# Chunk scores ahead of the side step of each pair, and the maxima's transfers ahead of those of keys and y

**Profiler page.** One profiled execution on the slowest core, in us unless ns is written; L12 is line 12 of the kernel. 1 busy time (PEld: TensorE's weight loads), 2 busy tenths in 40 slices (PEclk: granted clock), 3 DMA queues, 4 the chain that ended last, 5 costly groups with the idle time before them and its releaser, 6 DMA issues.

```text
span 1274.0 us, 41173 instructions
## 1 busy us (share of the span) xinstructions
PE 1039.8 (82%) x17952; PEld 501.6 (39%) x17952; DVE 906.8 (71%) x1760; ACT 798.8 (63%) x882; POOL 450.1 (35%) x411
## 2 busy tenths in 40 slices
PE   2588878888887888878888788888878888788896
PEld 1234334343443434335343353434434343343434
DVE  8767686776777667686666867767777686867772
ACT  1358566674756657566575666757576585666764
POOL 4353251514415143250532506234162433515121
PEclk9699999999999999989989999998999899999999
DMA  1853647345274452645426464462745435373440
GB/s 53 163 105 70 125 83 149 72 96 100 61 151 87 95 94 63 139 87 108 96 56 131 87 120 85 86 121 67 150 87 106 94 73 126 79 139 68 92 86 11
DMA packets 114172, 122.96 MB, mean 97 GB/s; under 512 B 19053, under 2 KB 80877, under 8 KB 113886
## 3 DMA queue, kind: packets, MB, share of 16 engines
q1 hardware_dynamic: 113994, 120.33, 46.9%
HBM read 10.24 MB, written 4.19 MB: 11 GB/s over the span
## 4 chain that ended last, share of the span: by engine, by line
DVE 41%; PE 32%; SPq 10%; POOL 6%; issue 5%; ACT 4%; DMA 2%; DVEq 0%; ACTq 0%; POOLq 0%
DVE mx L681 17%; DVE gated L704 8%; SPq L315 5%; ACT arena L534 4%; SPq L323 3%; PE c_bank L927 3%; PE u_bank L956 3%; PE u_bank L844 3%; PE ring L940 3%; PE s_bank L883 3%; PE ring L905 3%; PE u_bank L850 2%; DVE v_dg L671 2%; DMA q_st<-m_parts 2%; DVE xn L606 2%
## 5 line engine op out<-in xcount | busy, mean ns | idle before, releaser
L549 ACT ACTIVATE arena<-ring 128x1024 f32<-128x1024 f32 x512 | 498.1, 1021 | 368.1 <-PE ring L905 368.0
L455 POOL TENSOR_TENSOR gated<-gated 128x512 f32<-128x512 f32 x128 | 174.2, 1361 | 592.5 <-DVE gated L704 591.3
L905 PE MATMUL ring<-t_st,w_st 99*32 99x512 bf16 x4096 | 279.4, 388 | 0.0
L534 ACT ACTIVATE arena<-ring 128x1024 f32<-128x1024 f32 (+1 forms) x256 | 218.0, 927 | 59.8 <-PE ring L940 59.6
L681 DVE TENSOR_REDUCE mx<-s_bank 128x1 f32<-128x512 f32 (+1 forms) x256 | 159.1, 622 | 100.3 <-PE s_bank L883 97.0
L905 PEld LDWEIGHTS ring<-t_st,w_st 99*32 99x32 bf16 x4096 | 113.2, 98 | 197.7 <-issue 117.4
L681 DVE TENSOR_REDUCE mx<-c_bank 128x2 f32<-128x384 f32 (+1 forms) x384 | 165.6, 459 | 0.0
L940 PE MATMUL ring<-q_st,k_st 64*64 64x64 bf16 (+2 forms) x4096 | 98.3, 218 | 68.5 <-DMA q_st<-m_parts 35.4
L917 PE MATMUL g_bank<-arena,weights 128*32 128x512 f32 x1024 | 144.3, 637 | 0.0
L917 PE MATMUL u_bank<-arena,weights 128*32 128x512 f32 x1024 | 138.1, 612 | 0.0
L940 PEld LDWEIGHTS ring<-q_st,k_st 64*64 64x64 bf16 x4096 | 68.0, 108 | 138.7 <-ACT arena L534 80.3
(11 more groups left out here) (115 smaller groups left out, 1336.8 us busy)
## 6 DMA issues: line engine op xcount, KB each, us to landing
gated<-gates SPq DMA_DIRECT2D x256, 256.0 KB, 5.4
t_st<-t_parts SPq DMA_DIRECT2D x96, 128.0 KB, 4.7
q_st<-q_parts SPq DMA_DIRECT2D x96, 128.0 KB
k_st<-k_parts SPq DMA_DIRECT2D x96, 128.0 KB, 2.5
xt<-in_x SPq DMA_DIRECT2D x16, 256.0 KB, 4.8
y<-in_x SPq DMA_DIRECT2D x16, 256.0 KB, 3.0
out<-y SPq DMA_DIRECT2D x16, 256.0 KB, 5.6
q_st<-m_parts SPq DMA_DIRECT2D x192, 4.0 KB, 2.3
```

The source lines that it names most:

```text
L455: nc.gpsimd.tensor_tensor(gated[:, 2 * j, :], gated[:, 2 * j, :], gated[:, 2 * j + 1, :], ALU.add).then_inc(halves_added, 1)
L534: nc.scalar.activation(prob_half[g // 4][:, g % 4, at:at + UNIT_WIDTH[n]], src, ACT.Exp).then_inc(prob_ready, 1)
L549: nc.scalar.activation(hid[:, gi % G_RING, :, :], ring[:, gi % 2, :, :], ACT.Gelu).then_inc(hid_ready, 1)
L905: ins = mm(ring[32 * q:32 * (q + 1), gi % 2, a, :], w1_st[:, t * P + 32 * q:t * P + 32 * (q + 1)], t_st[p][:, h, :], start=True, stop=True)
```

**Old kernel.**

| | before |
|---|---|
| time, median of 3 runs | 1273.54 us (1269.55 to 1276.46) |
| profiled execution: its time, its span | 1276.1 us, 1274.0 us |
| TensorE busy | 1039.8 us (82%) |
| VectorE busy | 906.8 us (71%) |
| ScalarE busy | 798.8 us (63%) |
| GpSimd busy | 450.1 us (35%) |
| chain that ended last | VectorE 41%, TensorE 32%, transfer queue 10%, GpSimd 6%, ScalarE 4% |

**Task.**

```python
xn = layernorm(x)
# attention: 16 heads of 8; query block 0 sees all 512 keys, each other block of 64 sees its neighbours
att = einsum(q_block, k_window) * scale
o   = softmax(att) @ v_window            # then @ Wo + bo
# experts: 8 heads of 16, 16 experts with 64 hidden units, the best two by softmax weight
t    = xn @ Wm + bm
hmid = gelu(t @ W1[e] + b1[e]);  eo = hmid @ W2[e] + b2[e]
comb = sum over the top two of gate[e] * eo[e]      # then @ Wo + bo
return x + attention(xn) + experts(xn)
```

**Patch.** In each pair the four chunk scores are made ahead of the side step on TensorE, and the maxima are taken ahead of the evacuation of the side step on VectorE; the list that numbers the uses of the banks follows. On the transfer queue the second half of the maxima goes out before the keys' parts and y of the same batch; both were ahead of it.

```diff
@@ uses_of_gelu
     for i in range(PAIRS):
+        order += [("ch", 2 * i), ("ch", 2 * i + 1)]
         if i in beside:
             order.append(beside[i])
-        order += [("ch", 2 * i), ("ch", 2 * i + 1)]
@@ transfer queue
-            def softmax_phase(p, more):
+            def softmax_phase(b, p, more):
                 uses.phase(uses_of_softmax(more))
                 place_max(1, p)
+                if more:
+                    restack_k(1 - p)
+                load_y(b)
                 if more:
                     spread_gates()
@@ transfer queue, gelu_phase
                 place_max(0, p)
                 if early:
                     restack_q(1 - p)
-                    restack_k(1 - p)
-                load_y(b)
@@ transfer queue, body
-                softmax_phase(p, more)
+                softmax_phase(b, p, more)
@@ VectorE, gelu_phase
                 for i in range(PAIRS):
+                    take_max(2 * i)
+                    take_max(2 * i + 1)
                     if with_out and i == TURN_O0:
                         normalise_o(0)
...
                     if early and i == LOGITS:
                         take_logits()
-                    take_max(2 * i)
-                    take_max(2 * i + 1)
@@ TensorE, gelu_phase
                     hidden(2 * i, p)
-                    beside(i, with_out, early)
                     if with_out and i == 0:
                         attend(1, ATTEND_AT[i])
...
                     score_chunks(i, p)
+                    beside(i, with_out, early)
```

**Effect.** Faster: a run takes 8.2% less time than it did.

| | before | with the change |
|---|---|---|
| time, median | 1275.0 us (1269.55 to 1277.25, 4 runs) | 1169.86 us (1164.72 to 1175.17, 4 runs) |
| ratio, with 95% interval | | 0.918 (0.913 to 0.924) |
| span of the profiled execution | 1274.0 us | 1165.2 us |

What follows compares the result with a forecast made beforehand. It expected tensor work to bound each pair, not the full alternation of VectorE and TensorE. 4.3 us (gelu) and 2.4 us (transfers) made 6.7 us per batch, 100 us over 15 batches, discounted to about 85: 1188 us, range 1150 to 1235.

Steps and rivals of the forecast that it cites:

- the overlap: Gelu-phase pairs: scores ahead of the projection let VectorE take maxima while it runs; up to 1.11 us leaves the chain.
- the 8 us: Gelu phase: TensorE, busy 41.90 of 49.90 us, sets a floor, so 8 us is the most that can go.
- The gelu term: Gelu phase, new order within pairs: half of what could go, about 4.3 us per batch, as an estimate.
- The price of 1.11 us: Pair that makes t: up to 1.11 us leaves the chain; nine such pairs, at most about 10 us.
- The transfer term: Fifth head group's scores: their wait for the maxima's transfers goes, 2.4 us per batch, 35.4 us in 15 batches.
- The discount: Combination behind the fifth group still waits for the last gated halves; gain cut from 100 to about 85 us.
- undiscounted sum of 100 us: Whole kernel: 6.7 us per batch over 15 batches, before the cut to about 85 us.
- The slower case: Side product 0.3 us later behind the chunks, VectorE idles, late keys delay the next phase: about 1290 us; chance slower 0.04.

**Why the prediction was right, and where its terms were off.**

The prediction said 1188 us (1150 to 1235), faster with a chance of 0.90. The change made the kernel faster, 1169.86 us, ratio 0.918 (0.913 to 0.924).

**The main cause.** In the pairs of the gelu phase, TensorE's side step (a projection or transpose) waited for VectorE's last gating, and VectorE's maxima waited for the scores behind that side step, so that the two engines took turns. With the scores ahead on TensorE and the maxima ahead on VectorE, the maxima run while the side step does. Shown by undoing parts: with this order alone the kernel took 1190.21 us (0.932), 87 us less by the ratio, and its gelu phase fell from 56.3 to 50.9 us per batch. VectorE's waits for six side results fell from 134.1 to 20.2 us under the whole change. The clock is not the cause: gelu phases during which the granted clock of TensorE stayed at its upper level, 2.4 GHz, took 56.09 us before and 50.21 us after (means, first and last phase left out), and those during which it fell once 56.89 and 51.80 us.

**Both orders are needed.** With TensorE's order alone the kernel took 1272.62 us (0.995), since the score banks then came free late behind the evacuations (TensorE's wait for them rose from 9.1 to 81.8 us); with VectorE's alone 1298.37 us (1.016), since its maxima had no scores yet (its wait for them rose from 97.0 to 237.3 us). The prediction named the overlap, which needs both, and did not say what each is worth. The expectation that TensorE's order would win 30 us on the three pairs whose side result ScalarE takes was wrong: it won 6.

**The new floor.** The prediction held that TensorE's work would bound the pairs afterwards, and that at most the 8 us could go in which it was idle in a gelu phase. In the pair of t, the distance from one projection to the next fell from 3.95 to 3.21 us, and the whole of it is TensorE's work back to back. In one gelu phase TensorE's idle time fell from 8.0 to 3.1 us. When 109.2 us of VectorE's work was left out (part of the maxima), the kernel before gained 61.5 us, and the changed kernel 24.8 us. Of the 24.8 us some 17 are the work (an estimate: 16 phases, each 1.0 to 1.1 us shorter at like clock); the rest goes with a clock that fell less often. From the first to the last of the nine side steps in a row (the fifth to the thirteenth pair) the changed kernel took 27.52 us, and 27.42 us with that work left out. So the work left out no longer sets the pace there. TensorE is not free of VectorE even so: ahead of the logits it waits for a gating to free their bank, 40.3 us in 15 batches before and 26.8 us after.

**The gelu term was too small.** The prediction took half of what could go, 4.3 us per batch (half of its 8 us would be 4.0), and measured were 5.8 us (56.31 to 50.55 us, mean of 16 phases). Halving was the step that failed: it came from no row. The price of 1.11 us for each of nine pairs, 10 us in all, was too high. The eight distances between the nine side steps shrank by 4.9 us together (32.40 to 27.52 us), and unevenly: by 1.37 us behind the values, 0.74 behind t, and 0.16 behind xn and behind q, whose results ScalarE takes. For the pair of t, TensorE's pieces after add up to the new distance: 1.06 us projection, 0.99 second matmul, 0.87 hidden, 0.28 scores, 3.20 us in all.

**The transfer term was too large.** The prediction booked 2.4 us per batch, the whole wait for the maxima before the fifth head group, as if nothing else stood behind it. With the maxima's transfers ahead TensorE still waits 1.1 us at the same place in each batch, for ScalarE's exponentials, so that at most some 1.26 of the 2.36 us could go. In two batches of the kernel before, where that wait was 1.10 and 1.17 us and the clock did not fall, the softmax phase already took 17.7 us. With the transfers alone the softmax phase lost 1.9 us (19.71 to 17.80 us) and the kernel took 1249.02 us (0.979); but there the clock fell to half during 1 of 15 softmax phases, and before during 9, in two of them twice. At like clock the phase went from 18.07 to 17.69 us where it does not fall, and from 20.50 to 19.31 us where it falls once: an estimate of 0.9 us per batch for the transfers, from these rows, and 1.0 us for the rarer fall. All four runs with the transfers alone took 1248.6 to 1250.3 us at mean clocks of 0.960 to 0.963, so the profiled one is no exception among them; that the order of the transfers makes the fall rarer is not shown.

Within the whole change the phase lost only 1.1 us (to 18.57 us): 8 of its 15 softmax phases take 19.3 us or more, and the others 17.7 us. In all 15 the difference is the granted clock in the combination behind the fifth group: 1.00 in the short phases, where it takes 1.95 us, and 0.53 to 0.59 in the long ones, where it takes 3.14 to 3.60 us. One of the short:

```profile
446.13:448.13 2.00, 0.71 (x34) 0.52 (x32) 1.93 (x4) 2.00 (x4) 0.69 (x1) 1.00 0.57 156
448.13:450.13 2.00, 2.00 (x32) 0.59 (x26) 1.93 (x3) 1.39 (x2) 0.97 (x1) 1.00 0.59 157
```

and the next batch, with 3.33 us:

```profile
514.00:516.00 2.00, 0.71 (x31) 0.52 (x30) 1.93 (x4) 2.00 (x4) 0.68 (x1) 0.96 0.58 153
516.00:518.00 2.00, 2.00 (x20) 0.59 (x16) 1.93 (x3) 1.39 (x2) 0.97 (x1) 0.50 0.51 131
```

(windows of the changed kernel: length, busy time of PE, PEld, DVE, ACT and POOL, then the clock, DMA share and GB/s.) In the first the clock stays at its upper level, 2.4 GHz; in the second it falls to half, 1.2 GHz. TensorE was busy for 0.71 of the 2.00 us ahead of it in both. Why it falls in one and not in the other is open.

**The discount.** The prediction took 15 us off for a combination that waits for the last gated halves. That wait is there, but small: its weight load waited 4.3 us in all for GpSimd's additions before, and 10.7 us after, 0.4 us more per batch. The larger loss, the 1.1 us per batch for ScalarE, was not in the prediction. The two take 23 of the 35.4 us of wait, which leaves some 12 us as an estimate, close to the 0.9 us per batch above. That the undiscounted sum of 100 us came near the measured 105 us is luck: the gelu phases gave 92 us where 64 were booked, and the softmax phases 17 us where 35 were.

**The other side.** The slower case, that side results would come later behind the scores and the late keys would hold up the next phase, did not come: VectorE's waits for the six side results fell to 20.2 us in the whole run instead of growing, and the gelu phases that follow the late keys are as short as those without them (50.55 and 50.91 us).

**What to carry to other kernels.**

Where two engines take turns in a loop, look in the chain for the work that waits behind another step for no reason of its own: put it ahead on the engine that makes it and on the engine that takes it, since either alone moved next to nothing or cost time here (0.995 and 1.016, against 0.932 for both). Then price the new loop by adding up the pieces of the engine that remains, pair by pair, rather than by a share of the idle time; here that was seen to fit for one pair, after the fact. In a queue that is worked through in order, the transfer that something waits for goes ahead of those that nobody needs yet. Before booking the wait that this removes, ask what the same instruction would wait for next: of 2.36 us per batch, 1.1 us stayed as a wait for ScalarE. And compare at like clock: the 27 us that the transfers alone took off are, by the estimate above, about 13 us of transfers, and a clock that fell less often.

**What the hardware showed that I had not expected.**

The same stretch of the softmax phase meets two granted clocks in one execution, and the combination takes 1.95 us at one and 3.33 us at the other, though in these two batches the 2 us ahead of it are alike in busy time (0.71 us). In the changed kernel a softmax phase in which the clock falls is about 1.65 us longer (19.3 to 19.4 against 17.70 us), and 8 of 15 are such: 0.9 us per batch, as much as the order of the transfers is worth there. The Trainium skill says in "TensorE: Matmul & The Clock Gate" (Part 1) that the gate does not start its observation anew with a kernel; by that, the same work could meet it differently from batch to batch. The trace agrees in that both levels occur behind like stretches; no run here tests it.
